# Turning summed outputs back to tokens: two full-width transposes in place of four 64-column products with the identity

## What was changed

In both stages the four products of a turn become two transposes. Before, each of two 128-column blocks of the output was made in two halves: the weights are 64 token columns of `yt` (the second half reaches past the 93 tokens, into columns of the next tokens or zeros), the moving data the 128 x 128 identity. After, each block is one `transpose`, with all 93 token columns as weights and the same identity moving; it writes 93 partitions instead of 128. Waits, banks and readers stay.

```diff
@@ experts: turn_outputs
             for b in range(2):
-                for t in halves():
-                    last = nc.tensor.matmul(bank[XB][t, b * 128:(b + 1) * 128], yt[:, p, b * T:b * T + 128][:, t],
-                                            k.c("ident"), start=True, stop=True)
+                last = nc.tensor.transpose(bank[XB][0:T, b * 128:(b + 1) * 128], yt[:, p, b * T:(b + 1) * T], k.c("ident"))
             last.then_inc(s_ytr, 1)
@@ last stage: turn_outputs
             for b in range(2):
-                for t in halves():
-                    last = nc.tensor.matmul(bank[TB_][t, b * 128:(b + 1) * 128], yt[:, p, b * T:b * T + 128][:, t],
-                                            k.c("ident"), start=True, stop=True)
+                last = nc.tensor.transpose(bank[TB_][0:T, b * 128:(b + 1) * 128], yt[:, p, b * T:(b + 1) * T], k.c("ident"))
             last.then_inc(s_ytr, 1)
```

## The program it belongs to

```python
h = concat([tokenize(x), txt], axis=1)             # (128, 93, 64)
h = h + window_attention(layernorm(h))             # 8 heads, windows of 64 tokens
h = h + experts(layernorm(h))                      # 8 experts, 64 -> 256 -> 64, gelu, top 2 weighed
h = h + time_mix(layernorm(h))                     # causal mix along the tokens
h = h + shared_mlp(layernorm(h)) + 4_experts(...)  # 64 -> 128 -> 64 -> 64 each, relu, top 2 weighed
```

## Where the time went without the edit

| | |
|---|---|
| time, median of 3 runs | 1024.62 us (1022.71 to 1026.72) |
| the profiled execution: time, span | 1025.28 us, 1023.5 us |
| TensorE busy, of the span | 938.1 us, 92% |
| VectorE, ScalarE, GpSimd busy | 83%, 76%, 49% |
| 360 to 680 us (experts): TensorE, VectorE, ScalarE | 320.00, 260.49, 257.47 of 320 us |
| 830 to 1010 us (last stage): TensorE, VectorE, ScalarE | 174.34, 157.40, 135.00 of 180 us |
| the turn, experts: matmul records, busy | 256, 20.0 us |
| the turn, last stage: matmul records, busy | 256, 19.4 us |

### Profiler output for the unedited kernel

The page is one execution under the profiler, slowest core; times in us unless marked ns, Lnnn a source line. Parts: engine busy times, 40 slices in busy tenths (PEclk is TensorE's granted clock), DMA queues, the critical chain, the costliest instruction groups (busy, mean ns, idle before and its releaser), DMA issues.

```text
span 1023.5 us, 39386 instructions
## 1 busy us (share of the span) xinstructions
PE 938.1 (92%) x12228; PEld 735.9 (72%) x12228; DVE 846.6 (83%) x3264; ACT 782.3 (76%) x1971; POOL 499.2 (49%) x1010
## 2 busy tenths in 40 slices
PE   3599888888897999999999999998999999999997
PEld 1266666666665889999999999987888666666664
DVE  0878999998997688888788888878999888888884
ACT  1388888888895687877888888888889677777774
POOL 1566666666662223233332333336888444444442
PEclk9599999999997899999999999998999999999999
DMA  5800000000000222222223222220000000000000
GB/s 200 267 17 10 2 1 0 0 0 0 0 2 1 64 85 68 61 71 80 61 61 89 62 61 79 74 63 2 1 0 0 3 17 14 14 15 15 15 16 20
DMA packets 17988, 41.15 MB, mean 40 GB/s; under 512 B 5190, under 2 KB 8806, under 8 KB 17126
## 3 DMA queue, kind: packets, MB, share of 16 engines
q1 hardware_dynamic: 17344, 40.17, 13.4%
q10 hardware_dynamic: 576, 0.13, 0.1%
HBM read 36.34 MB, written 3.43 MB: 39 GB/s over the span
## 4 chain that ended last, share of the span: by engine, by line
PE 68%; ACT 13%; issue 8%; DVE 7%; DMA 1%; DVEq 1%; POOL 1%; ACTq 0%; SPq 0%; POOLq 0%
PE bank L1323 16%; PE bank L1340 16%; PE bank L1835 5%; PE bank L656 5%; PE bank L1814 3%; PE bank L1845 2%; PE bank L722 2%; ACT a_q L823 2%; PE bank L1589 2%; PE bank L1564 2%; ACT m_wt L1256 1%; ACT a_e L852 1%; PE bank L1107 1%; PE bank L1880 1%; PE bank L447 1%
## 5 line engine op out<-in xcount | busy, mean ns | idle before, releaser
L1396 ACT ACTIVATE e_hidden<-bank,consts 128x372 f32<-128x372 f32 x512 | 264.6, 568 | 72.8 <-PE bank L1323 69.4
L1340 PE MATMUL bank<-e_hidden,consts 128*64 128x186 f32 x2048 | 210.9, 322 | 0.0
L1323 PE MATMUL bank<-x_columns,w_hi 128*64 128x372 f16 x1024 | 170.8, 323 | 0.0
L1323 PE MATMUL bank<-x_columns,w_lo 128*64 128x372 f16 x1024 | 170.4, 323 | 0.0
L1340 PEld LDWEIGHTS bank<-e_hidden,consts 128*64 128x64 f32 x2048 | 156.7, 137 | 7.0
L358 POOL TENSOR_TENSOR norm_parts<-normed,norm_parts 93x256 f16<-93x256 f32 x128 | 86.6, 677 | 117.2 <-DVE norm_parts L340 113.4
L270 POOL TENSOR_TENSOR var_eps<-variances,eps 93x4 f32<-93x4 f32 x96 | 31.3, 326 | 229.3 <-DVE variances L258 229.1
L1441 DVE SCALAR_TENSOR_TENSOR e_weighed<-bank,consts,e_weights 128x186 f32<-128x186 f32 x192 | 70.1, 407 | 45.0 <-PE bank L1340 42.6
L232 DVE BATCH_NORM_STATS2 stats<-residual 93x6 f32 (+1 forms) x512 | 86.5, 209 | 20.5 <-DMA residual<-tokens 19.8
L274 POOL TENSOR_TENSOR rstd<-var_eps,neghalf 93x4 f32<-93x4 f32 x96 | 97.2, 1012 | 7.5
L914 POOL TENSOR_TENSOR a_kmask<-a_k,consts 128x752 f32<-128x752 f32 x64 | 91.9, 1455 | 6.1 <-ACT a_k L812 5.6
(11 more groups left out here) (228 smaller groups left out, 2636.7 us busy)
## 6 DMA issues: line engine op xcount, KB each, us to landing
e_weights<-weights_by_expert SPq DMA_DIRECT2D x128, 186.0 KB, 3.6
pixels<-in_x SPq DMA_DIRECT2D x4, 1536.0 KB, 8.5
out<-residual SPq DMA_DIRECT2D x32, 93.0 KB
residual<-in_txt SPq DMA_DIRECT2D x2, 1232.0 KB
consts<-in_f SPq DMA_DIRECT2D x1, 2418.5 KB, 23.3
weights_by_expert<-e_wt SPq DMA_DIRECT2D x64, 5.8 KB
consts<-in_f SPq DMA_DIRECT2D x1, 500.5 KB, 3.9
residual<-tokens SPq DMA_DIRECT2D x12, 32.0 KB, 2.1
```

Source lines behind the costliest of these rows:

```text
L1323: last = nc.tensor.matmul(bank[HB + c % AHEAD][s * D:(s + 1) * D, 0:N], w[:, c * 128 + s * D:c * 128 + (s + 1) * D], xt[:, p, 0:N], start= ...
L1340: last = nc.tensor.matmul(of_pair(YB + j % 2)[s * D:(s + 1) * D, e, :], w2[:, c, :], hid[:, c % RING, s * HALF:(s + 1) * HALF], start=c % ...
L1396: nc.scalar.activation(hid[:, c % RING, :], bank[HB + c % AHEAD][:, 0:N], ACT.Gelu, bias=b1[:, c:c + 1], scale=1.0 / WS0).then_inc(s_g, 1)
```

## Forecast, written ahead of the run

TensorE was taken as the limit where the change acts; 0.14 + 0.23 + 0.1 = 0.47 us a visit against 0.44 loses about 2 us over 64 visits, giving 1026.5 us, 8 times in 10 between 1017 and 1035 us.

## Timing with the edit

Change in run time: +0.56%.

The kernel after takes 1028.01 us (median of 20 runs, 1025.0 to 1030.55), the kernel before 1023.45 us in as many runs. The ratio is 1.0056, 95% interval 1.0041 to 1.007: slower by 5.7 us, 4.2 to 7.2. The profiled execution took 1029.08 us, its span is 1027.3 us.

What follows compares the result with a forecast made beforehand.

Steps and rivals of the forecast that it cites:

- TensorE is the limit in both stages: Experts' and last stage: what one visit to the turn gains or loses enters the span almost whole, 32 times in each.
- a transpose costs some 0.116 us: At the turn: two full-width transposes take 0.23 us, at the 0.116 us each of attention's eight, saving 0.21 us a visit.
- going in: From 64-column products to the turn's first full-width transpose: it starts about 0.14 us late, part possibly a wait for data.
- coming out: From the turn's full-width records back to 64-column pairs: about 0.1 us lost together.
- the sum: One visit to the turn after the change: 0.14 + 0.23 + 0.1 = 0.47 us, against 0.44 before.
- the forecast loss of about 2 us: Both stages: 64 visits at 0.47 us instead of 0.44 lose about 2 us, so the time hardly moves.
- The likeliest case: Whole kernel: time within 0.5% of the kernel before, chance 0.45.
- The case named for a faster kernel: At the turn: weights load in the shadow of earlier products; a visit takes 0.33 us, kernel 1017 us; over 0.5% faster: 0.22.
- the dearest case: At the turn: both width changes drain TensorE, about 0.20 us each, kernel 1037 us; slower by over 0.5%: 0.33.

## Afterwards

### Why the prediction was right about the mechanism and too small in its size

The main cause: each visit to the turn now takes TensorE from 64-column work to full width and back, and around the two transposes that loses 0.32 us, while two transposes instead of four 64-column fp32 products save 0.22 us. A visit takes 0.54 us instead of 0.44, each step of both stages is 0.10 us longer, and 64 x 0.10 = 6.4 us, against 5.7 us measured (4.2 to 7.2). That the loss comes once for a visit is shown: with each transpose made twice it stayed as it was. That width alone can make 0.20 us of it is shown with another, small product. At 0.20 us a visit would have gained 0.02 us, so the other 0.12 us, whose cause is only in part located, decides the sign.

- That TensorE is the limit in both stages, so that a visit's loss goes into the span almost whole, was right. The experts' step grew from 11.139 to 11.239 us, the last stage's from 6.465 to 6.565 us, both by what a visit lost.
- That a transpose costs some 0.116 us, and two 0.23 us, was right for transposes that follow others. With every transpose made twice, a step grew by 0.22 us in the experts' stage and 0.19 us in the last: 0.10 to 0.11 us for one. That the pair holds TensorE for 0.39 us is not its own price; four hold it for 0.60.
- That changing width has a price both ways was right. With one full-width fp16 product over 8 columns added to the kernel before, a step grew by 0.26 and 0.28 us; with the same product made as two of 64 columns, by 0.07 and 0.09 us; added beside the transposes of the kernel after, by 0.03 us and nothing. The Trainium skill bears on this in TensorEngine Tiling (Array Packing), Key Properties: changing the tiling mode, not just the tile, drains TensorE. The traces here agree that a change costs time, at 0.20 us for the width of that small product and 0.32 us around the transposes; that TensorE stands empty meanwhile no run here shows.
- The terms that were mis-sized are the two changes, each by a little. The prediction put going in at 0.14 us and coming out at 0.1 us; the kernel after shows 0.17 and 0.15 us. Going in, 0.10 us pass before the first transpose, and the second starts 0.18 us behind it instead of 0.11: 0.07 us. Coming out, the next line starts 0.21 us behind the second instead of 0.11: 0.10 us, and the eight records there lose 0.05 us. So the sum was 0.47 us where 0.17 + 0.22 + 0.15 = 0.54 was measured, and the forecast loss of about 2 us is a third of the 5.7 us that came.
- The time, 1028.01 us, lies in the range of 1017 to 1035 us and 1.5 us above the forecast, but that flatters the forecast: the kernel before was at 1023.45 us in the same runs, 1.2 us under its first median. The likeliest case was a change within 0.5%; the ratio of 1.0056 lies just beyond, and its interval, 1.0041 to 1.007, holds the bound.
- The case named for a faster kernel, that the gap going in is a wait for data and disappears, did not occur. The small product waits for the same things as the turn, in full width it starts 0.09 us late, in 64 columns at once. Nor did the dearest case, 0.20 us for each change and 1037 us: they cost 0.17 and 0.15 us.

Both sizes could have been read more closely in the trace of the kernel before. Attention's eight transposes start at 190.94 us; the second (a view of 191.27 to 191.3 us) follows after 0.16 us, the later ones 0.11 us apart:

```profile
191.10 0.38 PE L722 MATMUL bank<-consts,a_e 128*128 128x128 f32 x2
```

The average over the eight, 0.116 us, spreads those 0.05 us, while a lone pair pays all of it. The price of coming out had been read from four full-width fp32 records in time mixing that take 0.54 us to the next 64-column pair, which is then 0.03 us slow itself. Set against that average they leave 0.1 us; at their own pace of 0.11 us they leave 0.54 - 0.44 + 0.03 = 0.13 us, nearer to the 0.15 measured.

Open is what makes up the difference of 0.12 us between the toll of the small fp16 product and that of the fp32 transposes. The late second transpose is 0.07 us of it, for a single product has no second record. Part of that needs neither a change of width nor a transpose: in time mixing of the kernel before, plain fp32 products of full width stand behind fp16 products of full width, and there too the second record (a view of 740.16 to 740.2 us) starts 0.15 us behind the first, the later ones 0.11 us apart:

```profile
739.66 0.33 PE L366 MATMUL bank<-consts,norm_parts 93*128 93x93 f16 x4
739.83 0.65 PE L1589 MATMUL bank<-time_weights,t_kv 93*128 93x93 f32 x4
739.98 0.39 PE L1589 MATMUL bank<-time_weights,t_kv 93*128 93x93 f32 x2
```

A plain fp32 product of full width in the turn's place would tell the transposing from the type; it was not run.

### What to carry to other kernels

Before a few narrow products are merged into fewer wide ones, look at what stands next to them on TensorE: here a lone stretch of two full-width transposes among 64-column products lost 0.32 us, more than the 0.22 us that two transposes saved on four products. Wide work pays when it stands together, since the toll came once for a stretch: two more transposes cost 0.10 to 0.11 us each, and another full-width product 0.03 us or nothing. To have the transpose without the change of width is no way out by the Trainium skill: in TensorEngine Tiling (Array Packing), Gotcha 2: Feature Incompatibilities, it lists fp32 transpose mode as excluded by column tiling; no run here shows it.

### What the runs showed that was not expected

- A change of width is paid in more than the gap ahead of it: the second transpose starts 0.18 us behind the first where later ones follow after 0.11, and the eight records behind take 0.68 us instead of 0.63. Going in cost 0.17 us, coming out 0.15 us.
- A releaser named beside a gap need not be its cause. The trace puts the 0.30 us idle before the transpose's weight load down to a VectorE instruction; the gap comes and goes with the width of the product behind it, under the same waits.
- Two 64-column products over 8 columns, added to each visit, made the steps 0.07 and 0.09 us longer, where 0.03 us was expected.
